# Eight-batch transformer step: negated row maxima through another DMA queue, no matmuls of ones behind their transpose, expert weights loaded by halves, five engine lists in a new order

**Profiler page.** How to read it: one execution, slowest core, us unless ns; L and a number is a source line. 1 busy time by engine, 2 the same in 40 slices (tenths; PEclk the granted TensorE clock), 3 DMA queues, 4 the chain that set the end, 5 groups by cost and what they waited for, 6 DMA issues and landing times.

```text
span 438.7 us, 8367 instructions
## 1 busy us (share of the span) xinstructions
PE 347.8 (79%) x2777; PEld 264.6 (60%) x2777; DVE 248.5 (57%) x561; ACT 202.8 (46%) x543; POOL 198.3 (45%) x244
## 2 busy tenths in 40 slices
PE   6628799696998997997997887754451699999993
PEld 2414466573865865866757656442331698989982
DVE  3264446578688797787887865665326432322320
ACT  2403465485693873965955728442110233242320
POOL 3631313595565755745844916455132213232422
PEclk9577699899899998998998789855555699999999
DMA  8781655616517427547167002599720202011121
GB/s 248 293 210 33 148 127 94 154 28 147 129 34 143 101 75 164 133 114 204 29 146 198 4 22 98 182 399 369 243 63 16 82 1 66 28 59 47 33 62 37
DMA packets 36696, 52.25 MB, mean 119 GB/s; under 512 B 10495, under 2 KB 28744, under 8 KB 36390
## 3 DMA queue, kind: packets, MB, share of 16 engines
q1 hardware_dynamic: 27948, 34.69, 31.2%
q10 hardware_dynamic: 7056, 12.41, 8.7%
q0 software_dynamic: 1648, 4.59, 3.5%
HBM read 42.81 MB, written 9.31 MB: 119 GB/s over the span
## 4 chain that ended last, share of the span: by engine, by line
PE 57%; DVE 12%; DMA 11%; POOL 7%; issue 6%; ACT 3%; ACTq 2%; SPq 1%; DVEq 0%; POOLq 0%
PE ps L580 53%; DMA W<-nmT 7%; PE ps L584 4%; ACTq L1183 2%; DVE hold L1615 2%; DVE mx L1718 2%; POOL W L1483 2%; POOL W L1474 1%; POOL W L1491 1%; DMA prepi<-in__lenS 1%; DVE W L1615 1%; DMA W<-d_delta 1%; DMA d_q<-hold 1%; DVE W L1618 1%; ACT hold L1004 1%
## 5 line engine op out<-in xcount | busy, mean ns | idle before, releaser
L580 PE MATMUL ps<-W 125*32 125x112 f32 (+2 forms) x1280 | 92.2, 275 | 31.5 <-DMA W<-nmT 17.4
L580 PEld LDWEIGHTS ps<-W 125*32 125x32 f32 (+2 forms) x1280 | 68.4, 130 | 54.2 <-DMA W<-nmT 20.3
L1718 DVE TENSOR_REDUCE mx<-ps 112x2 f32<-112x750 f32 x64 | 59.9, 936 | 40.0 <-PE ps L580 39.3
L1192 ACT ACTIVATE W<-ps 125x448 f32<-125x448 f32 x96 | 50.9, 544 | 31.8 <-PE ps L580 31.1
L580 PE MATMUL ps<-hold,proj 128*128 128x128 f32 (+2 forms) x288 | 55.1, 340 | 3.4 <-ACT W L1111 2.3
L1366 ACT ACTIVATE hold<-ps,consts 128x128 f32<-128x128 f32 x88 | 25.0, 369 | 50.5 <-PE ps L580 50.5
L580 PEld LDWEIGHTS ps<-hold,proj 128*128 128x128 f32 x288 | 39.5, 199 | 12.5 <-ACT W L1111 3.6
L584 PE MATMUL ps<-consts,hold 112*128 112x112 f32 (+3 forms) x136 | 28.9, 304 | 22.5 <-DMA hold<-d_x,hold 5.5
L1595 POOL DMA_INDIRECT out_x<-hold x11 | 16.3, 1479 | 62.5 <-DVE hold L1996 62.5
L580 PE MATMUL ps<-hold 128*128 128x128 f32 (+4 forms) x256 | 37.6, 300 | 8.5 <-DVE hold L1615 5.8
L580 PE MATMUL ps<-W,hold 128*128 x176 | 40.9, 386 | 0.0
(11 more groups left out here) (167 smaller groups left out, 588.2 us busy)
## 6 DMA issues: line engine op xcount, KB each, us to landing
W<-in_L_ffn_W SPq DMA_DIRECT2D x10, 1024.0 KB, 12.2
W<-in_L_ffn_W ACTq DMA_DIRECT2D x6, 1024.0 KB, 6.3
d_k<-W SPq DMA_DIRECT2D x16, 281.2 KB, 3.4
W<-d_k SPq DMA_DIRECT2D x16, 281.2 KB
hold<-in_ctxT SPq DMA_DIRECT2D x8, 375.0 KB, 3.6
W<-d_k SPq DMA_DIRECT2D x16, 187.5 KB
W<-d_q SPq DMA_DIRECT2D x48, 56.0 KB, 2.9
d_x<-hold ACTq DMA_DIRECT2D x8, 224.0 KB, 3.3
```

Of the source, the lines that this page charges most:

```text
L580: return pe.matmul(o, lhsT=l, rhs=r, start=start, stop=stop, skip_group_check=True)
L1192: act.activation(pexp[g % 2][0:LT, t, :], pE[n % 2][0:LT, 0:HG * T], ACT.Exp).then_inc(exp_done, 1)
L1718: dve.tensor_reduce(mx[:, 2 * i:2 * i + 2], pS[0:T, :, 0:L], X, ALU.max).then_inc(mx_done, 1)
```

**Timings so far.**

| what | before |
|---|---|
| time, median of 3 runs | 436.2 us (435.6 to 441.53) |
| the profiled execution's own time, and its span | 440.44 us, 438.7 us |
| TensorE busy, of the span | 347.8 us, 79% |
| VectorE busy | 248.5 us, 57% |
| ScalarE busy | 202.8 us, 46% |
| GpSimd busy | 198.3 us, 45% |
| mean granted TensorE clock | 0.859 |

**Computes.**

```python
x = x + xcond0(layernorm(x), ctx, ctx, tau, delta, Wq, bq, Wk, bk, Wv, bv, Wo, bo)  # 16 heads
x = x + ffn0(layernorm(x), w1, conv_w, conv_b, w2)     # quantize, up, conv, silu, quantize, down
x = x + xcond1(ctx, layernorm(x), len, p_t, W_a, W_c)  # window of 16 around p_t, gauss, tanh
x = x + ffn1(layernorm(x), W1, b1, W2, b2, Wr, br)     # argmax expert, gelu, gate
# in xcond0:
scores = (einsum('bhqd,bhkd->bhqk', q, k) * tau + delta) / sqrt(16)
p_attn = softmax(scores, axis=-1)
```

**Modification.** The three DMAs of the negated maxima (`a_stack`) go from ScalarE's queue to that of the sync engine, at the end of its list but for one stage. The eight matmuls of ones that followed the transpose in `a_max`, and their wait, are gone. `w_early`, which waited for what the expert weights overwrite and loaded half an expert per turn, is split: its waits stay there, the load becomes `w_half`, and both come some turns earlier. The lists of all five engines are put in another order; those of GpSimd and most of VectorE's and ScalarE's are cut here.

```diff
--- before.py
+++ after.py
@@ -508,6 +508,15 @@
                                  src[16 * tq:16 * tq + 16]).then_inc(qst_loaded[b % 2], 16)
 
             @batch
+            def a_stack(b):
+
+                sp.wait_ge(nmT_sb, b + 1)
+                if b >= 2:
+                    sp.wait_ge(st_ps, 12 * (b - 1))
+                for t in range(3):
+                    sp.dma_start(qst[b % 2][KD + t:KD + t + 1], nmT[16 * t:16 * t + 16, :]).then_inc(nm_loaded[b % 2], 16)
+
+            @batch
             def w_delta(b):
 
                 if b == 0:
@@ -549,20 +558,21 @@
             sp.dma_start(ebn, A["L1_ffn_b2"]).then_inc(eb_loaded, 16)
             load_rows(1)
             load_ctx(1)
-            for i in range(B + 5):
-                w_delta(i - 2)
-                w_win(i - 1)
-                p_kwrite(i - 2, 0)
-                p_ge(i - 2)
-                w_tab(i - 2)
+            for i in range(B + 4):
+                w_delta(i - 1)
                 p_qwrite(i - 2)
                 p_kread(i - 2, 0)
+                p_ge(i - 2)
                 p_qread(i - 2)
+                w_tab(i - 4)
                 p_kwrite(i - 2, 1)
+                p_kread(i - 2, 1)
+                p_kwrite(i - 1, 0)
+                p_rows(i)
                 p_ctx(i)
-                p_kread(i - 2, 1)
-                p_rows(i)
-                w_eb(i - 5)
+                w_eb(i - 4)
...
@@ -713,10 +723,6 @@
                 if b >= 1:
                     pe.wait_ge(o_evac, b)
                 tr(pOb[0:3 * NH, 0:T], nm[:, :, :].rearrange("p t h -> p (t h)"), idb).then_inc(nmT_ps, 1)
-                if b >= 1:
-                    pe.wait_ge(exp_done, KT * NG * b)
-                for _ in range(8):
-                    mm(pE[1], onesb[:, :], onesb[:, :].unsqueeze(1).to_broadcast([128, 4, 128]), True, True)
@@ -876,56 +882,56 @@
 
 
             for i in range(B + 6):
+                a_scoresT(i - 2, 7)
+                t_h(i - 3, 0)
+                a_pv(i - 2, 1)
                 a_scores(i - 1, 1)
-                a_scoresT(i - 2, 6)
+                a_scoresT(i - 2, 8)
                 u_xn2T(i - 4)
-                p_G(i - 2)
+                a_scoresT(i - 2, 9)
                 t_h(i - 3, 1)
                 a_scores(i - 1, 2)
-                a_scoresT(i - 2, 7)
                 u_sc(i - 4)
-                a_scoresT(i - 2, 8)
-                a_pv(i - 2, 1)
+                a_scoresT(i - 2, 10)
                 w_sum(i - 1)
+                p_G(i - 2)
                 a_scores(i - 1, 3)
-                p_k(i, 0)
-                a_scoresT(i - 2, 9)
-                a_scores(i - 1, 4)
-                a_scoresT(i - 2, 10)
-                u_router(i - 6)
-                p_k(i, 1)
-                a_scores(i - 1, 5)
                 a_scoresT(i - 2, 11)
                 a_pv(i - 2, 2)
+                a_scores(i - 1, 4)
+                p_k(i, 0)
+                u_router(i - 6)
+                a_pv(i - 2, 3)
+                a_scores(i - 1, 5)
+                p_k(i, 1)
+                a_scores(i - 1, 6)
                 u_alT(i - 4)
+                t_oT(i - 2)
                 p_x(i)
-                a_scores(i - 1, 6)
-                a_pv(i - 2, 3)
+                a_scores(i - 1, 7)
                 p_q(i)
                 u_wc(i - 4)
-                t_oT(i - 2)
-                a_scores(i - 1, 7)
+                t_onT(i - 2)
+                w_bo(i)
+                a_max(i - 1)
+                p_V2(i - 2)
                 u_xn3T(i - 5)
-                t_onT(i - 2)
-                p_V2(i - 2)
+                t_oproj(i - 2)
                 t_amcT(i - 3)
-                t_oproj(i - 2)
-                a_max(i - 1)
-                t_dg2(i - 3)
                 p_v(i, 0)
                 a_scoresT(i - 1, 0)
                 a_scoresT(i - 1, 1)
+                t_dg2(i - 3)
+                a_scoresT(i - 1, 2)
+                a_scoresT(i - 1, 3)
+                a_scoresT(i - 1, 4)
+                a_pv(i - 1, 0)
                 t_down(i - 3)
-                w_bo(i)
-                a_scoresT(i - 1, 2)
+                a_scoresT(i - 1, 5)
                 p_v(i, 1)
-                a_scoresT(i - 1, 3)
                 t_xqT(i - 2)
-                a_scoresT(i - 1, 4)
+                a_scoresT(i - 1, 6)
                 a_scores(i, 0)
-                a_pv(i - 1, 0)
-                a_scoresT(i - 1, 5)
-                t_h(i - 2, 0)
 
             pe.wait_ge(filled, 1)
             pe.wait_ge(routed, OH)
@@ -1054,6 +1060,10 @@
                     act.wait_ge(delta_written, 16)
                     act.wait_ge(ge_written, 16)
                     act.wait_ge(win_written, 16)
+
+            @batch
+            def w_half(b):
+
                 if b < 6:
                     load_half(act, b // 2, b % 2)
@@ -1174,15 +1184,6 @@
                 copy(V2[b % 2][:, :], pY[0:WC, 0:D]).then_inc(V2_made, 1)
 
             @batch
-            def a_stack(b):
-
-                act.wait_ge(nmT_sb, b + 1)
-                if b >= 2:
-                    act.wait_ge(st_ps, 12 * (b - 1))
-                for t in range(3):
-                    act.dma_start(qst[b % 2][KD + t:KD + t + 1], nmT[16 * t:16 * t + 16, :]).then_inc(nm_loaded[b % 2], 16)
-
-            @batch
             def a_exp(b, n):
 
                 g, t = divmod(n, KT)
...
@@ -1297,58 +1298,58 @@
-            for i in range(B + 17):
-                a_stack(i - 13)
-                p_kh(i - 12, 1)
-                p_ew(i - 12)
-                p_v(i - 12, 0)
-                w_ffn(i - 2)
-                p_km(i - 12, 1)
-                a_exp(i - 13, 0)
-                w_cast(i - 13, 0)
-                a_exp(i - 13, 1)
...
+            for i in range(B + 10):
+                a_exp(i - 7, 2)
+                p_v(i - 6, 0)
+                a_exp(i - 7, 3)
+                p_km(i - 6, 1)
+                w_early(i - 9)
+                a_exp(i - 7, 4)
+                w_cast(i - 7, 1)
+                a_exp(i - 7, 5)
+                p_v(i - 6, 1)
+                t_xqT(i - 8)
+                a_exp(i - 7, 6)
+                u_ln3(i - 10)
+                a_exp(i - 7, 7)
+                u_ln(i - 9)
+                a_exp(i - 7, 8)
+                u_xn2T(i - 9)
+                t_center(i - 8, 0)
+                w_half(i - 9)
+                a_exp(i - 7, 9)
+                w_cast(i - 7, 0)
+                a_exp(i - 7, 10)
+                p_G(i - 7)
+                u_e(i - 9)
+                a_exp(i - 7, 11)
+                t_center(i - 8, 1)
...
+                p_V2(i - 7)
+                p_cu(i - 6)
+                a_exp(i - 6, 0)
+                a_exp(i - 6, 1)
...
@@ -1883,43 +1884,43 @@
-            for i in range(B + 18):
...
+            for i in range(B + 6):
+                w_sum(i - 1)
+                w_bo(i - 1)
+                a_neg(i - 2)
+                t_silu(i - 4, 1)
+                a_nmT(i - 2)
+                t_amax(i - 4)
+                u_stats3(i - 5)
+                w_scale(i - 2)
+                t_x1(i - 3)
...
```

More of the change, by code:

```diff
@@ L551, in _ @@
             load_ctx(1)
-            for i in range(B + 5):
-                w_delta(i - 2)
-                w_win(i - 1)
-                p_kwrite(i - 2, 0)
-                p_ge(i - 2)
-                w_tab(i - 2)
+            for i in range(B + 4):
+                w_delta(i - 1)
                 p_qwrite(i - 2)
                 p_kread(i - 2, 0)
+                p_ge(i - 2)
                 p_qread(i - 2)
+                w_tab(i - 4)
                 p_kwrite(i - 2, 1)
+                p_kread(i - 2, 1)
+                p_kwrite(i - 1, 0)
+                p_rows(i)
                 p_ctx(i)
-                p_kread(i - 2, 1)
-                p_rows(i)
-                w_eb(i - 5)
+                w_eb(i - 4)
+                a_stack(i - 2)
+                w_win(i - 1)
             sp.wait_ge(pv_ps, NG * B)
@@ L1297, in u_xn3T @@
                 copy(cT[:, :, :], pZ[:, 0:DC * T].rearrange("p (k t) -> p k t", k=DC)).then_inc(xn3T_sb, 1)
-            for i in range(B + 17):
-                a_stack(i - 13)
-                p_kh(i - 12, 1)
-                p_ew(i - 12)
-                p_v(i - 12, 0)
-                w_ffn(i - 2)
-                p_km(i - 12, 1)
-                w_late(i)
-                a_exp(i - 13, 0)
-                w_cast(i - 13, 0)
-                a_exp(i - 13, 1)
[L1311 to L1351, removed]
@@ new lines, in _ @@
+            for i in range(B + 10):
[24 more added lines that the diff above has]
+                t_center(i - 8, 1)
+                w_late(i)
+                p_kf(i - 5, 0)
+                t_osb(i - 7)
+                w_ffn(i - 4)
+                t_tanh(i - 8, 0)
+                p_kh(i - 5, 0)
+                p_ln(i - 5)
+                w_gauss(i - 5)
+                p_kf(i - 5, 1)
+                u_alT(i - 9)
+                p_kh(i - 5, 1)
+                p_x(i - 5)
+                p_km(i - 5, 0)
```

(62 more changed lines are left out.)

**Predicted.** TensorE was taken to bound the steady loop; seven turns at 1.6 us give 11 us, less 2 us for VectorE stalls, so 436.2 - 9 = 427 us, 8 in 10 between 418 and 436.

**After the run.** Change in run time: -3.1%.

| what | before | after |
|---|---|---|
| time, median | 437.34 us (435.6 to 441.53) | 424.65 us (422.04 to 426.68) |
| ratio | | 0.969, interval 0.960 to 0.978 |
| profiled execution's own time, and its span | 440.44 us, 438.7 us | 424.34 us, 422.4 us |
| transpose of the maxima, first batch | 45.88 us | 44.69 us |
| transpose of the maxima, last batch | 258.72 us | 238.97 us |

The change is faster by 3.1%; the ratio is formed from the runs of both kernels and not from the two medians. The two transposes in the table cut the span in three: the start is 1.2 us shorter, the seven turns between them 18.6 us (212.8 to 194.3), and what follows them is 3.4 us longer (180.0 to 183.4).

A forecast was written before the change was run, and what follows sets the result against it.

The forecast's parts named there:

- TensorE sets the pace, and what it loses lies at one place, the wait behind the transpose of the maxima: Steady loop: TensorE busy 27.1 to 27.9 of 30 us; behind the transpose it runs 1.90 us of ones and stands 1.82.
- Without the ones the landing does not come sooner by that alone; what counts is the real work put in the gap: Gap behind `a_max`: third transpose, output projection and quantizer's maxima transpose bring 0.6, 1.0 and 0.3 us in; 0.4 us moves out.
- The landing of the maxima on the sync engine's queue counts zero: Sync queue: maxima may land faster or later, 3.0 us with little traffic, about 5.3 in the steady turn; counted as zero.
- 1.6 us a turn, seven turns, 11 us, less 2 for VectorE: Loop: some 1.6 us leave each of seven turns, 11 us; 2 us off as VectorE, busy up to 25.6 us, may stall.
- For the start, the drain and the experts nothing: Outside the loop, in the start, the drain and the experts, no gain or loss was counted.
- The strongest way to the other side: Loop: maxima issued 2 us later each turn, TensorE stands at lower clock, drain costs a few us: 442 us; over 2% slower 0.09.

**Why the prediction was right, and where a step failed.**

The forecast was 427 us, from 436.2; measured were 424.65 us against 437.34, a ratio of 0.969. The cause is as forecast in its core: each turn of the loop lost 1.9 us of matmuls of ones on TensorE, and in the new lists the gap behind the transpose of the maxima is filled with real work, so that they do not come back as standing. TensorE's busy time fell by 1.97 us a turn and its standing by 0.29 us. Put back into the changed kernel, the ones cost 8.5 us (433.14 us, a ratio of 0.991 to the kernel before, so that the new lists with the ones still in gain only 0.9%). Taken out of the kernel before, with its lists kept, they gave nothing that stands out from the spread (436.79 against 438.54 us), for TensorE then stood 23.1 us on the maxima between 70 and 240 us instead of 16.2, and the clock behind the gap of a turn was 0.54 where it had been 0.70. No run put the new order of one engine's list alone into the kernel before, so how the lists share the gain is not shown.

- **TensorE sets the pace, and what it loses lies at one place, the wait behind the transpose of the maxima.** Right for the standing: between 70 and 240 us that wait was 16.2 us and is 0.8 after. A second loss had no term in the sum, the lower clock behind the wait (below).
- **Without the ones the landing does not come sooner by that alone; what counts is the real work put in the gap.** The first half is right: with the ones taken out of the kernel before, the maxima landed in 4.5 us, with them in 4.6. The second is in part shown. Its evidence is the kernel that kept all else of the change, with the maxima on ScalarE's queue, and put the window's value product, the third transpose and the output projection ahead of the maxima's transpose again: 459.32 us against 426.44 without these edits. A part of that is a new wait on VectorE, 1.88 us in one turn read, and the maxima also leave later there, behind the key reads, so the size is not the gap's alone.
- **The landing of the maxima on the sync engine's queue counts zero.** This step failed. They landed in 2.5 us instead of 4.6. The forecast looked at the queue and saw key and context transfers ahead of them; the queue is not what decides, since on ScalarE's queue they land in 2.8 us with the new lists and in 4.5 us when the stages around the transpose stand as before. In these kernels what goes with it is whether they leave ahead of the writing of queries and the reading of keys, or behind. The Trainium skill, "DMA: Bandwidth & Descriptors", section "Issuing engines are not separate DMA queues", says that DMAs run on the same 16 engines and interleave whichever engine starts them; the runs agree, with 424.65 and 426.44 us for the two queues.
- **1.6 us a turn, seven turns, 11 us, less 2 for VectorE.** This term was too small: a turn fell by 2.26 us on the mean of five, and the loop by 18.6 us, some 3 of which may be the profiled execution's own (440.44 us against a median of 437.34). It left out one stage that the new list also moves behind the transpose, the window's value product. In one turn of the changed kernel, read row by row, the gap holds 1.03 us of it, 0.41 us of the third transpose of layer two (counted as 0.6), 1.03 us of the output projection and 0.32 us of the transpose of the quantizer's maxima: 2.8 us where 1.9 were counted, and 2.4 us a turn less the 0.4 us moved out. That comes near the 2.26 us, but the clock has a part in those too. The deduction was right in kind: 10.9 us between 70 and 240 us are waits for VectorE now, against 3.5 before, and 6.3 us more are waits for the next batch's scores. So the faster landing gave little, as other waits took its place.
- **For the start, the drain and the experts nothing.** The start gained 1.2 us, drain and experts lost 3.4 us, 2.2 of them between the last transpose of the maxima and the first expert matmul (85.4 to 87.7 us). What in the new lists costs them was not tried. The two misses, a loop gain that was too small and a drain that was left out, have opposite signs; that the total came out within 3 us is in part luck.
- **What had no term at all: where the expert halves are issued.** With them just ahead of the query reads the changed kernel took 449.54 us, 25 us more than 424.65 and slower than the kernel before. The query reads then land in 5.9 us instead of 3.8, and TensorE's waits ahead of the next batch's scores between 70 and 240 us go from 6.3 to 15.9 us. The kernel before issued its halves sooner than the change but after those reads, so whether the move itself gained anything is not shown; the forecast of a gain was right on a condition that it had not seen, that the halves stay out of the way of the query reads.
- **The strongest way to the other side: the sync engine, held by its waits on keys, issues the maxima late, and the clock falls, 442 us.** It did not happen in the change. The old lists with the maxima on the sync engine's queue, ahead of the queries, show the same danger with the transfers the other way round: 458.17 us, 20 above the kernel before, with waits of 1.6 to 5.9 us a turn ahead of the next batch's scores. By the timeline queries and keys were held up behind the maxima, and in the longest waits met a half expert besides. In the changed kernel the scores wait 1.13 us in one turn read.

The clock belongs to the picture. Behind a turn's wait for the maxima the kernel before ran 5.6 us at a granted clock of 0.70, which mixes the two levels 1.2 and 2.4 GHz; after the change it is 1.00 in the stretch behind the gap of one turn read. The Trainium skill, "TensorE: Matmul & The Clock Gate", "Part 1: The HAM clock gate", puts it that the default state is throttled and activity releases the throttle; the runs agree, with 0.54 and 0.50 in the stretches behind longer waits, without the ones and with the old order around the transpose. Over five turns the mean rose only from 0.94 to 0.98, but that is not small beside 2.26 us a turn. Each of the five turns before ran at 0.94 or 0.95, and after the change only the first two did. In these two the changed kernel kept TensorE busy for 22.98 and 26.89 us, while the kernel with the maxima back on ScalarE's queue, at 1.00 there, needed 21.68 and 25.13 us for all but the same matmuls. From these an estimate of 1.3 to 1.8 us for a turn at 0.94, and of 0.8 to 1.1 us a turn for the three of five turns that the change spares. No run separates this part from the ones and the waits; the busy times do not simply add up.

**What to carry to other kernels.**

Filler matmuls in a wait cost next to nothing here while the wait was there, as they fill it and hold the clock, and taking them out alone gained nothing; the gain came when real work from elsewhere in the turn took their place, and then they had to go. Before moving a small, urgent DMA to another queue, look at what is issued just ahead of it and just behind it on all queues: here the landing went with the order in time and not with the queue, and the sync engine, which issues in order, passed a delay on to what stood behind. When a sum is made of the work that moves, go through every line of the list that moves: the one left out here was worth 1 us a turn. A bulk load with time to spare still needed a place in the turn where no short transfer was waited for.

**What was not expected of the hardware.**

Three DMAs of 3.5 KB each took a median of 4.5 to 4.6 us to land in the kernels where, in most turns, key reads are issued 0.3 to 1.7 us ahead of them on another queue, and 1.8 to 2.8 us where they go first, on either queue. A half expert of 1 MB on ScalarE's queue, issued just ahead of query reads on the sync engine's queue, raised their landing from 3.8 to 5.9 us. And a stand of 3 to 4 us cost TensorE twice, once by itself and once by the clock of 0.50 to 0.70 in the 5 to 6 us that followed. So the matmuls of ones were no pure loss: with them back in the changed kernel, two turns that had run at a clock of 0.94 ran at 1.00 and were 0.6 and 0.5 us shorter.
